# A three-layer CIN tower in fp32: layer 0 runs three chunks ahead of layer 1, and six weight loads and a store change places

### What is the reference?

```python
e = stack([tbl_f[ids[:, f]] for f in range(39)], axis=1)      # 512 x 39 x 16
h = x0 = e
for W, b in ((W0, b0), (W1, b1), (W2, b2)):                   # 200 outputs each
    z = einsum('bfd,bgd,ofg->bod', x0, h, W) + b[None, :, None]
    h = relu(z); xs.append(h)                                 # h: 512 x 200 x 16
z = sum(concatenate(xs, axis=1), axis=2)                      # 512 x 600
h = concatenate([z, dense_ctx], axis=1)
h = maximum(h @ W_top1 + b_top1, 0); h = maximum(h @ W_top2 + b_top2, 0)
y = h @ W_top3                                                # 512 x 1
```

### What does the change do?

Layer 0, the x0 rows that feed it, and the store and the load of its result all move one chunk further ahead: in step c they serve chunk c+3 (the x0 side c+4) instead of c+2 (c+3). Step 0 has layer 0 of chunks 2 and 3. On ScalarE, `hidden_hi` now comes before `pairs_hi`. On SyncE, the first six loads of W2 come before the last call of `ahead`, and the store of z1 of chunk 62 with its load moves from W2's group 8 to group 15. The number of buffers is unchanged.

```diff
@@ sync @@
             def ahead(c, u):
-                if has(c + 3):
-                    store_x0t(c + 3, 1 - u)
+                if has(c + 4):
+                    store_x0t(c + 4, u)
                 if c >= 1:
                     store_z1t(c - 1, 1 - u)
+                if has(c + 4):
+                    load_far(c + 4, u)
                 if has(c + 3):
-                    load_far(c + 3, 1 - u)
-                if has(c + 2):
-                    store_z0t(c + 2, u)
-                    load_h1(c + 2, u)
+                    store_z0t(c + 3, 1 - u)
+                    load_h1(c + 3, 1 - u)
...
             load_h1(0, 0)
+            store_x0t(3, 1)
+            load_far(3, 1)
             store_z0t(1, 1)
             load_h1(1, 1)
-            for c in range(NCH - 2):
+            store_z0t(2, 0)
+            load_h1(2, 0)
+            for c in range(NCH - 3):
                 ahead(c, c % 2)
 
             for k in range(NOG):
                 load_out(w2, b2, 1, k)
             for g in range(NSLOT - NOG):
                 load_group(w2, 1, g)
+            ahead(NCH - 3, 1)
...
             for g in range(NSLOT - NOG, NG):
                 load_group(w2, 1, g)
-                if g == 8:
+                if g == 15:
                     store_z1t(NCH - 2, 0)
                     load_h(NCH + 2, 0)
@@ gpsimd @@
             sum0(1)
-            steps = 12
+            product0(pool, nc.gpsimd, 3)
+            sum0(2)
+            rest0(pool, nc.gpsimd, 3)
+            steps = 11
...
-                if has(c + 3):
-                    product0(pool, nc.gpsimd, c + 3)
-                if has(c + 2):
-                    sum0(c + 2)
-                if has(c + 3):
-                    rest0(pool, nc.gpsimd, c + 3)
+                if has(c + 4):
+                    product0(pool, nc.gpsimd, c + 4)
+                if has(c + 3):
+                    sum0(c + 3)
+                if has(c + 4):
+                    rest0(pool, nc.gpsimd, c + 4)
@@ scalar @@
             def step1(c):
                 u = c % 2
-                if has(c + 3):
-                    take_near(c + 3, 1 - u)
+                if has(c + 4):
+                    take_near(c + 4, u)
                 if c >= 1:
                     relu12(c - 1)
+                hidden_hi(c + 1, 1 - u)
                 pairs_hi(c + 1, 1 - u)
-                hidden_hi(c + 1, 1 - u)
-                if has(c + 2):
-                    take_z0(c + 2)
-                    relu0(c + 2)
+                if has(c + 3):
+                    take_z0(c + 3)
+                    relu0(c + 3)
+                if has(c + 5):
+                    take_chunk(c + 5)
                 if has(c + 4):
-                    take_chunk(c + 4)
-                if has(c + 3):
-                    product_hi(c + 3, 1 - u)
+                    product_hi(c + 4, u)
                 take_zo(c + 1, 1 - u)
@@ vector @@
-                    if q == 6 and has(c + 2):
-                        z0_add(c + 2)
-                    if q == 8 and has(c + 2):
-                        turn0(c + 2, u)
+                    if isinstance(c, int) and c == 0:
+                        if q == 4:
+                            z0_add(2)
+                        if q == 6:
+                            turn0(2, 0)
+                        if q == 11:
+                            z0_add(3)
+                        if q == 13:
+                            turn0(3, 1)
+                    elif q == 6 and has(c + 3):
+                        z0_add(c + 3)
+                    elif q == 8 and has(c + 3):
+                        turn0(c + 3, 1 - u)
@@ tensor @@
-                    if q == 1 and has(c + 3):
-                        turn_x0(c + 3, 1 - u)
-                    if q == 4 and isinstance(c, int) and c == 0:
-                        outer(0)
-                    if q == 4 and has(c + 2):
-                        layer0(c + 2)
+                    if q == 1 and has(c + 4):
+                        turn_x0(c + 4, u)
+                    if isinstance(c, int) and c == 0:
+                        if q == 2:
+                            layer0(2)
+                        if q == 4:
+                            outer(0)
+                        if q == 9:
+                            layer0(3)
+                    elif q == 4 and has(c + 3):
+                        layer0(c + 3)
```

More of the change, by code:

```diff
@@ L721, in step2 @@
                 relu12(NCH + c - 1)
+                hidden_hi(NCH + c + 1, 1 - u)
                 pairs_hi(NCH + c + 1, 1 - u)
-                hidden_hi(NCH + c + 1, 1 - u)
                 take_zo(NCH + c + 1, 1 - u)
@@ L735, in _ @@
             relu0(0)
+            take_chunk(3)
             product_hi(1, 1)
-            take_chunk(3)
+            take_near(3, 1)
             take_z0(1)
@@ L741, in _ @@
             pairs_hi(0, 0)
+            take_chunk(4)
             product_hi(2, 0)
+            take_z0(2)
             take_zo(0, 0)
+            relu0(2)
+            product_hi(3, 1)
             for c in range(NCH - 2):
@@ L1038, in _ @@
             layer0(0)
+            turn_x0(3, 1)
             layer0(1)
```

### What does the profiler show before the change?

How to read it: one execution, slowest core, us unless ns; L and a number is a source line. 1 busy time by engine, 2 the same in 40 slices (tenths; PEclk the granted TensorE clock), 3 DMA queues, 4 the chain that set the end, 5 groups by cost and what they waited for, 6 DMA issues and landing times.

```text
span 2585.7 us, 45858 instructions
## 1 busy us (share of the span) xinstructions
PE 2416.5 (93%) x11792; PEld 2103.8 (81%) x11792; DVE 1941.3 (75%) x5521; ACT 534.9 (21%) x1188; POOL 1411.7 (55%) x1015
## 2 busy tenths in 40 slices
PE   0799999999999999999998699999999999999999
PEld 0688888878888878888887588888888888888885
DVE  4577777677776777877776888888888888888884
ACT  4222222222222222222222211111111111111111
POOL 6467766677757677566665543444434443444330
PEclk9999999999999999999999899999999999999999
DMA  6333333333333233333335522221222212221210
GB/s 175 71 72 71 71 71 76 67 73 71 72 83 71 62 78 65 80 79 78 78 79 122 135 46 46 49 49 43 43 49 49 46 41 47 49 49 40 46 37 1
DMA packets 422061, 169.76 MB, mean 66 GB/s; under 512 B 145922, under 2 KB 421392, under 8 KB 422009
## 3 DMA queue, kind: packets, MB, share of 16 engines
q1 hardware_dynamic: 417017, 167.96, 28.8%
q0 software_dynamic: 4992, 1.29, 0.6%
HBM read 149.95 MB, written 19.17 MB: 65 GB/s over the span
## 4 chain that ended last, share of the span: by engine, by line
PE 72%; POOL 9%; DMA 6%; issue 5%; SPq 4%; DVE 3%; ACT 0%; DVEq 0%; POOLq 0%; ACTq 0%
PE y_ps L987 14%; PE y_ps L988 13%; PE y_ps L990 13%; PE y_ps L989 13%; PE zo_ps L974 9%; DMA area<-z_turned 4%; PE zo_ps L975 4%; POOL area L524 3%; POOL po_lo L324 2%; PE z_ps L963 2%; POOL area L320 2%; DVE acc L847 2%; DMA z_turned<-z_turn 1%; PE z_ps L964 1%; SPq L408 1%
## 5 line engine op out<-in xcount | busy, mean ns | idle before, releaser
L847 DVE SCALAR_TENSOR_TENSOR acc<-y_ps,x,acc 128x200 f32<-128x200 f32 x4736 | 1647.8, 416 | 522.5 <-PE y_ps L990 498.2
L987 PE MATMUL y_ps<-w_hi,hT 128*128 128x500 f32 (+1 forms) x2048 | 802.1, 392 | 24.7 <-DVE acc L847 21.1
L988 PE MATMUL y_ps<-w_hi,hT 128*128 128x500 f32 (+1 forms) x2048 | 787.4, 384 | 0.0
L990 PE MATMUL y_ps<-w_st,hT 126*128 126x500 f32 (+1 forms) x2048 | 786.5, 384 | 0.0
L989 PE MATMUL y_ps<-w_lo,hT 128*128 128x500 f32 (+1 forms) x2048 | 785.8, 384 | 0.0
L320 POOL TENSOR_TENSOR area<-area,near_out 117x1280 f32<-117x1280 f32 x127 | 375.2, 2954 | 243.9 <-DMA area<-z_turned 243.7
L974 PE MATMUL zo_ps<-w_out,po_hi 117*128 117x400 f32 (+1 forms) x1280 | 415.0, 384 | 67.7 <-POOL po_lo L324 67.7
L530 POOL TENSOR_TENSOR hT<-h_raw,hT 128x128 fp32r<-128x128 f32 x128 | 59.4, 464 | 753.3 <-ACT hT L688 753.3
L987 PEld LDWEIGHTS y_ps<-w_hi,hT 128*128 128x128 f32 x2048 | 390.9, 191 | 93.2 <-DVE acc L847 25.4
L989 PEld LDWEIGHTS y_ps<-w_lo,hT 128*128 128x128 f32 x2048 | 385.6, 188 | 70.6
L990 PEld LDWEIGHTS y_ps<-w_st,hT 126*128 126x128 f32 x2048 | 385.9, 188 | 69.7
(11 more groups left out here) (89 smaller groups left out, 1305.9 us busy)
## 6 DMA issues: line engine op xcount, KB each, us to landing
area<-z_turned SPq DMA_DIRECT2D x384, 195.0 KB
area<-x_turned SPq DMA_DIRECT2D x64, 409.5 KB
z_turned<-z_turn SPq DMA_DIRECT2D x512, 28.0 KB, 1.6
h_raw<-z_turned SPq DMA_DIRECT2D x128, 64.0 KB
h_raw<-z_turned SPq DMA_DIRECT2D x384, 21.0 KB
area<-w_dram SPq DMA_DIRECT2D x38, 200.0 KB
near_out<-x_turned SPq DMA_DIRECT2D x128, 58.5 KB
area<-w_dram SPq DMA_DIRECT2D x114, 65.6 KB
```

The costliest lines, as they stand in the source:

```text
L847: nc.vector.scalar_tensor_tensor(out=to, in0=part, scalar=scale, in1=to if f >= 2 else zo_sb[:, u, f * O:(f + 1) * O], op0=ALU.mult, op1=A ...
L987: nc.tensor.matmul(y, hT[:, u, 0, :], w_hi[:, cols], start=True, stop=False)
L988: nc.tensor.matmul(y, hT[:, u, 1, :], w_hi[:, cols], start=False, stop=False)
L990: nc.tensor.matmul(y, hT[0:RS, u, 2, :], w_st[0:RS, cols], start=False, stop=True).then_inc(y_done, 1)
```

### What were the times without the change?

| what | value |
| --- | --- |
| time, median of 3 (lowest to highest) | 2585.46 us (2580.26 to 2593.83) |
| the profiled execution's own time | 2587.47 us |
| its span | 2585.7 us |
| mean granted TensorE clock | 0.982 |
| TensorE matmuls busy | 2416.5 us (93%) |
| VectorE busy | 1941.3 us (75%) |
| GpSimd busy | 1411.7 us (55%) |
| ScalarE busy | 534.9 us (21%) |
| GpSimd `product_out`, one (L320, 117x1280) | 2954 ns |
| GpSimd `rest_out`, one (L324, 117x1280) | 2968 ns |
| GpSimd `rest0`, one (L324, 117x896) | 2149 ns |
| GpSimd gather, one (L524) | 978 ns |
| GpSimd addition to the sums, one (L538) | 614 ns |
| GpSimd `hidden_lo`, one of its two operations (L530) | 464 ns |
| ScalarE `pairs_hi`, one (L696) | 1265 ns |

### Did it help?

Faster: a run takes 0.51% less time than it did.

The changed kernel takes 2575.55 us (median of 14 runs, 2570.11 to 2582.43), the kernel before 2588.16 us (median of 14, 2580.26 to 2597.63). The ratio is 0.9949 with a 95% interval of 0.9936 to 0.9962: 13 us are gained where about 90 were forecast. The profiled execution of the changed kernel spans 2573.9 us.

A forecast was written before the change was run, and what follows sets the result against it. The prediction took TensorE to bound the kernel, idling while `outer` waits for the rest of the pairs. It summed 75 + 10 + 8 - 3 = 90 us gained, giving 2495 us, range 2470 to 2535 us.

The forecast's parts named there:

- Waits for the pairs: Layer 1, 240 to 1040 us: TensorE idles 49 us as pairs return late from DRAM; one more step of time cures it.
- GpSimd's work in a step with gathers: Layer 1 steps with gathers: GpSimd has about 17 us of work, less than 19.3 us, so it keeps up.
- VectorE, busy 156 us of 200 in the fast stretch, doesn't take over: Later part of layer 1, without gathers: VectorE's busy time was taken to leave room, so it would not become the bound.
- the steps fall from 21.3 to 19.3 us: Layer 1, 240 to 1040 us: each of 37.6 steps falls from 21.3 to 19.3 us, 75 us less.
- Without gathers: Later part of layer 1: TensorE is busy the whole time, 19.3 us a step; no gain was counted there.
- The clock: TensorE, 240 to 1040 us: granted clock returns from 0.97 to 1.00 once idling ends; its share lies within the 75 us.
- The start: Step 0 holds two layer 0s and GpSimd has more work ahead of `outer(1)`: 3 us lost.
- the first steps: Steps before 240 us, slower still than the later ones: perhaps 10 us gained.
- The change of layers: Between layers TensorE idles 14 us in 80; hidden rows of chunk 63 and loads issued earlier recover about 8 us.

### Why was the prediction wrong?

**The main cause.** The time came out 80 us above the forecast because VectorE's small copy of the next chunk's x0, made after half unit 12 of the 16 of a step, collides with GpSimd's product of the pairs in the changed kernel: it starts inside that product of 2.95 us and ends only with it, 0.04 us later. Undisturbed it takes 0.18 us. It took 2.4 us in the mean instead of 0.65 between 240 and 1040 us, and TensorE then waited for banks of PSUM, 69 us in 57 waits up to 1350 us, where it had waited 3 us for them before. With nothing but the copy moved three half units later the changed kernel took 2494.7 us, with the copy given to ScalarE 2491.4 us. The same move in the kernel before left it at 2587.2 us.

**Waits for the pairs.** The forecast said that TensorE idles because GpSimd gets the pairs too late from DRAM, and that one step more of lead ends this. The traces bear this out: TensorE's waits for the rest of the pairs fell from 60.3 to 5.7 us, and GpSimd kept up with the gathers in steps of 19.3 us once the copy was out of the way. GpSimd's work in a step with gathers was put at about 17 us; the durations that it was added up from make 16.3, and with the copy moved it measured 14.5 to 16.6.

**"VectorE, busy 156 us of 200 in the fast stretch, doesn't take over."** This is the step that failed, and with it the one that the steps fall from 21.3 to 19.3 us; they fell to 20.7. It judged VectorE by its share of busy time, in a stretch (1040 to 1240 us of the kernel before) where GpSimd was waiting for DRAM during VectorE's copy. That wait was what kept the two apart. Taking it away moved GpSimd's 2.9 us product over the copy. The sign was to be seen in the kernel before: the copy took 0.53 us near 1208 us, where 175 ns are its length in layer 2, and ended at 1208.44, with GpSimd's operation (1208.39). Up to about 0.95 us such a copy costs nothing; from there the step grows as the copy does (18.3 to 18.4 us plus the copy, in 57 steps of the changed kernel).

The Trainium skill, page "SBUF — State Buffer", section "Who interferes with whom", says that VectorE and GpSimd share one pair of SBUF ports, that a `tensor_scalar` of VectorE can take it in its modes with two ports, and that whichever starts first has it for its whole instruction. By that rule, the traces agree: a copy that began 0.35 us after GpSimd's product waited to its end (the copy ended at 1207.05 us, the product at 1207.01), and one that began 0.2 us ahead of the product took 0.29 us. The same section says that ScalarE waits on nobody, and ScalarE's copy under GpSimd's product took 0.23 us.

**Without gathers.** The forecast took the steps after chunk 45, in which GpSimd issues no gathers, to stay at 19.3 us. They rose to 20.5, which cost 19.3 us over 16 steps and gave back all that the part with gathers had gained (19.1 us from chunk 7 to 45, where 75 were forecast). With the copy moved, these two stretches gained 75.2 and 0.5 us. So the forecast's size for these steps was right for a kernel without the collision.

**The clock.** The granted clock was forecast to go from 0.97, a mean over both of its levels, to 1.00, the upper one of 2.4 GHz, once TensorE no longer idles. It went to 1.00, but TensorE still idled: 46.6 us from 240 to 1040 us, where 48.7 us were idle before. Per step of 99 instructions the idle time is 1.2 us instead of 1.3, and the busy time 19.5 us instead of 20.0. So most of the half microsecond that a step gained with gathers stands in shorter matmul time, as the higher clock would give, and hardly any in less idling: one wait was exchanged for another of the same size.

**The start.** For the fuller step 0, 3 us of loss were forecast. `outer` of chunk 1 starts 13.1 us later; 8.4 us of this are there when `outer` of chunk 0 starts. In step 0, layer 0 of chunk 2 now stands ahead of `outer(0)`, and VectorE has one wait of 12.2 us for the result of `outer(0)`, where the kernel before has one of 4.0 us. This is read from the traces; no run put it back alone. The following steps up to chunk 7 gained 7.3 us (10 forecast for the first steps), and 14.1 with the copy moved.

**The change of layers.** 8 us were forecast, 17.0 measured. With the order of W2's loads and of the z1 store put back alone, the kernel took 2579.75 us and 7.5 of the 17 us were lost. What brings the other 9.5 was not taken apart.

**The sum.** -13.1 + 7.3 + 19.1 - 19.3 + 17.0 = 11.0 us by the trace, up to `outer` of layer 2's second chunk (12.6 us by the medians of the whole time). With the copy moved it is -13.7 + 14.1 + 75.2 + 0.5 + 17.0 = 93.1 us, near the forecast of 90, in which the start and the change of layers were missed by about 10 us each, in opposite ways; that these two cancel is luck.

### What carries over to other kernels?

When a wait is removed from one engine, its work moves in time, so look at what runs beside it in the new place and not only whether the other engines have busy time to spare. Where VectorE and GpSimd both work in SBUF, an operation of VectorE whose duration varies by a factor beside equal ones, and which ends when GpSimd's does, is held and not working; give it a place where GpSimd waits for something, or give it to ScalarE. And when a change that ought to bring much brings little, and the waits it aimed at are gone, look for the new wait before the change is judged: here one number in one line was worth six times the whole change.

### What was not expected of the hardware?

- A held operation of VectorE stands in the profile as busy time. VectorE's busy share rose from 75% to 78% with equal work; on VectorE the hold shows only in the mean of one group (2403 ns beside 175 ns), never as idle time.
- A `tensor_tensor` with both inputs in SBUF is held too: `z_sum` took 0.69 us at 669.97 us and ended at 670.66, about when GpSimd's product did (670.43); undisturbed it takes 0.37. In the kernel before it took 762 ns in the mean from 240 to 1040 us; the 14 that took over 0.45 us between 160 and 1350 us all ended 0.22 or 0.23 us after GpSimd's product. VectorE's long sums, with one input in PSUM, were not held: in the changed kernel 536 of them lay wholly inside an operation of GpSimd and took 416 ns in the mean, and 589 met none and took 415.
- TensorE idled 24 us of 400 at a granted clock of 1.00 in the changed kernel, and 26 us of 400 at 0.97 in the kernel before. The idle times differ in length: between 240 and 1040 us the changed kernel has 37 waits of at most 1.7 us, 46.6 us in all, and the clock stayed at its upper level; the kernel before has 22 waits of up to 4.2 us for the pairs, 46.4 us in all, and behind such gaps, of 1.7 to 4.2 us, the clock fell to its lower level, 1.2 GHz, eleven times. The two kernels differ in more than the length of the gaps, so that the length decides is not shown.
